# Cross attentions: the first score pair issued one step ahead, both maxima in a row, queries and keys in one DMA, denominators of four steps in one DMA

## The chip, the cores and the metric

The kernel runs on one core of one Trainium2 chip. The metric is the device time of one execution in microseconds, as the median of several. A core has TensorE (PE, with its weight loads shown apart as PEld), VectorE (DVE), ScalarE (ACT), GpSimd (POOL), and SyncE (SP), which issues nearly all DMAs here. Each engine takes its instructions in the order in which they are written and waits on semaphores.

## The reference

Two decoder layers on x of 64 sequences by 64 positions by 256 features. Each layer adds to x a self attention, a cross attention with a context of the same shape, and a mixture of experts, each behind a layer norm. The change touches the two cross attentions alone. Both take a sequence's 64 positions as channels (8 heads of 8) and its 256 features as the tokens that attend to one another:

```python
# layer 0 (q also gets rotary embedding, as does k)
q, k, v = Wq @ x + bq, Wk @ c + bk, Wv @ c + bv          # [64, 64, 256]
scores = q_h^T k_h / sqrt(8)                              # per sequence and head, 256 x 256
out = Wo @ (softmax(scores) @ v) + bo
# layer 1: q, k, v all from x; a feature attends only to features in its local band (64 wide);
# relu of the projected output times the context, then a last projection w_ct
x = x + out
```

## The kernel before

The kernel is a row of stages, each with a barrier at its end. Stage b is the first cross attention and stage e the second; `feature_attention_stage(core, second)` writes both. Its 32 pairs (two sequences each, one tile of 128 rows) have four steps each (`UNITS`), one for four heads of the pair, u = 0 to 3. A loop body holds two pairs.

For every step j:

- `scores` (L925), in two halves called duos, multiplies queries and keys of two heads into `ps_scores[duo]`. In stage e `scores_bands` (L906) first puts the mask of the band there.
- `maxima` (VectorE, L1204) takes the maximum of each row, one instruction a duo, into `mx`.
- `queries_and_maxima` (`QM`, L897 and L900) puts the queries and the turned maxima into `ps_small`; ScalarE's `keep_queries` (L1041) copies that to `qm`, which so holds the queries with their maximum as one more row.
- `scores_T` (`sT`, L943), again in two duos, multiplies keys by `qm` into the one buffer `ps_sT`, the scores less their maxima, keys in the rows. ScalarE's `exps` (L1045) writes `pT`, one instruction a duo, and frees the buffer. In stage e GpSimd's `cut_band` (L1128) then clears what lies outside the band.
- `values` (L958), one step later, multiplies `pT` by the values and a column of ones into `ps_out`; VectorE's `keep_outputs` (L1213) copies that to `raw`.

Once a pair: projections `Pk`, `Pq` (L881) and `V` (L889) of later pairs into `ps_small`, a single buffer; VectorE's `projected` (L1192 to L1197), ScalarE's `keep_v`; GpSimd's `split`, which cuts queries or keys into a rounded part `hi` and a rest `lo` (L1101 to L1110). SP's `move_operands` (L797) moves them into `qk`, where each head has three neighbouring rows (hi, lo, hi for one side, hi, hi, lo for the other), so that one product gives the full precision. The denominators come out of `raw` by DMA (`gather_denominators`, L813); ScalarE inverts them (`reciprocals`, logarithm L1052 and exponential L1055) in step 1, between the two exponentials of that step; SP spreads them back (`spread_reciprocals`, L822), `divide` (L777) multiplies, `output` (L968) projects in step 3 and `residual` (L1219) adds. Stage e has `relu`, `gate` and `gate_output` (`Z`, L975) on top.

The order is written out by hand in the `body` of each engine. TensorE's for one step was: `QM`, then duo 0 of the next step's scores, `sT` duo 0, `values` of the step before, a projection (u = 3: `Pk`, 0: `Pq`, 1: `V`), duo 1 of the next step's scores, `sT` duo 1. `QM` waits until both maxima are taken. SP's order for a pair was: keys of the next pair (12 moves), the next context (stage b), the gather of four DMAs, queries of the next pair (12 moves), the spread of four DMAs. `ps_small`, `ps_sT` and `ps_out` have one buffer each, `qk`, `raw`, `pT` two.

Of the kernel before, what the change touches and what calls it, by code (L numbers as in the profile page):

```python
# [12 lines left out]
F32 = mybir.dt.float32  # L13
# [7 lines left out]
P = 128  # L21
# [595 lines left out]
def project_step(kind):  # L617

    return {"Pk": 3, "Pq": 0, "V": 1}[kind]


def xattn_orders(second):

    small, scores, out = [("Pk", 0), ("Pq", 0), ("V", 0), ("Pk", 1)], [("S", 0, 0), ("S", 0, 1)], []
    for g in range(STEPS):
        p, u = divmod(g, UNITS)
        small += [("QM", g)]
        if u == 3 and p + 2 < PAIRS:
            small += [("Pk", p + 2)]
        if u == 0 and p + 1 < PAIRS:  # L630
            small += [("Pq", p + 1)]
        if u == 1 and p + 1 < PAIRS:
            small += [("V", p + 1)]
        if g + 1 < STEPS:
            scores += [("S", g + 1, 0), ("S", g + 1, 1)]
# [36 lines left out]
OPERAND_LOADS = 16 * UNITS * PARTS  # L672
# [9 lines left out]
def feature_attention_stage(core, second):  # L682
# [4 lines left out]
    with Stage(core, "e" if second else "b") as s:  # L687
# [27 lines left out]
        hi = [sb(f"hi{v}", [P, 2, E], F32R) for v in two]  # L715
        lo = [sb(f"lo{v}", [P, 2, E], F32R) for v in two]
# [6 lines left out]
        den = sb("den", [P, E])  # L723
        lnden = sb("lnden", [P, E])
        rec = sb("rec", [P, E])
# [12 lines left out]
        ops_loaded = [sem(f"ops_loaded{v}") for v in two]  # L738
# [33 lines left out]
        def divide(eng, c, at):  # L772
            pair, v = c.body * 2 + at, at % 2
            eng.wait_ge(rec_loaded, 64 * pair + 64)
# [7 lines left out]
        def _(sp):  # L782
# [6 lines left out]
            def move_operands(c, at, which):  # L789

                pair, v = c.body * 2 + at, at % 2
                waits_apart(sp, core.passed, (lo_ready, 2 * pair + (2 if which == 0 else 1)))
# [14 lines left out]
            def gather_denominators(c, at):  # L807
# [4 lines left out]
                for u in range(UNITS):  # L812
                    sp.dma_start(den[ROW * u:ROW * u + ROW, :], every_fourth_row(raw[v][:, u, :], 1))\  # L813
                      .then_inc(den_loaded, 16)

            def spread_reciprocals(c, at):
# [4 lines left out]
                for u in range(UNITS):  # L821
# [1722 lines left out]
```

## Time and profile before

| | us |
|---|---|
| median of 3 runs | 4843.34 (4841.78 to 4868.11) |
| profiled execution, its time | 4853.56 |
| profiled execution, its span | 4852.0 |
| stage b, from the first to the last score | 928 |
| stage e, from the first to the last score | 978 |
| TensorE busy | 4048.0 (83% of the span) |
| VectorE, ScalarE, GpSimd busy | 2197.9, 1719.4, 1293.8 |
| mean granted TensorE clock | 0.769 |

The span is from the first to the last instruction of the profiled execution. The granted clock is that of TensorE as a share of 2.4 GHz, 0.50 being 1.2 GHz; its matmuls take about twice as long there. A matmul's end is modelled, so that busy TensorE is not TensorE at its peak, and starts of instructions are better to compare than ends. In timelines the number in brackets is the idle time of that engine ahead of the instruction and what ended it.

### The profile page before, as it was taken

What the parts mean: (1) busy time and instruction counts of PE and PEld (TensorE: products, weight loads), DVE (VectorE), ACT (ScalarE), POOL (GpSimd) and SP (SyncE); (2) the same over time, 40 slices, a digit from 0 to 9 for tenths busy, and PEclk for the clock granted to TensorE, in tenths of its full rate; (3) what the DMA queues carried; (4) which work ended last, traced back from release to release, by engine and by line L of the source; (5) the groups of instructions that cost most, each with busy time, mean ns of one, the idle gap of its engine ahead of it and who ended that gap; (6) DMA issues with size and microseconds to landing.
All of it is one profiled execution on the core that took longest, in us unless ns stands there. A gap on an engine that the chain in (4) does not pass through costs nothing. (4 is left out here: it accounts for less than half of the span.)

```text
span 4852.0 us, 77828 instructions
## 1 busy us (share of the span) xinstructions
PE 4048.0 (83%) x25622; PEld 2767.0 (57%) x25622; DVE 2197.9 (45%) x3687; ACT 1719.4 (35%) x3254; POOL 1293.8 (27%) x2235
## 2 busy tenths in 40 slices
PE   5886888888869296999999999999688888888855
PEld 4564454554449264566666666666455555556855
DVE  7885455444433743444444344443344444443312
ACT  3443333333331010555555555553233333332111
POOL 1222122111210042322222222221344444441033
PEclk8886566666669555999999999998656666666977
DMA  1000111111110134100000000000111111112034
GB/s 45 0 0 13 39 40 41 42 41 41 40 38 29 55 95 116 49 0 0 0 0 0 0 0 0 0 0 1 39 39 38 38 38 38 38 38 68 24 119 132
DMA packets 181889, 166.66 MB, mean 34 GB/s; under 512 B 44706, under 2 KB 171310, under 8 KB 181792
## 3 DMA queue, kind: packets, MB, share of 16 engines
q1 hardware_dynamic: 173072, 145.58, 10.5%
q0 software_dynamic: 8720, 19.81, 1.5%
q8 instruction: 59, 0.97, 0.1%
q14 instruction: 38, 0.31, 0.0%
HBM read 67.05 MB, written 27.00 MB: 19 GB/s over the span
## 5 line engine op out<-in xcount | busy, mean ns | idle before, releaser
L2011 PE MATMUL d_ps_chunk<-d_w_qkv,d_xT 128*128 128x512 f32 x1536 | 714.7, 599 | 0.6 <-ACT d_xT L2094 0.6
L2213 DVE TENSOR_REDUCE d_ss<-d_sq 128x4 f32<-128x512 f32 x256 | 175.3, 685 | 767.0 <-ACT d_sq L2115 767.0
L1128 POOL TENSOR_SCALAR_AFFINE_SELECT e_pT<-e_pT 128x128 f32<-128x128 f32 (+1 forms) x1024 | 336.7, 365 | 496.1 <-ACT e_pT L1045 491.0
L2011 PEld LDWEIGHTS d_ps_chunk<-d_w_qkv,d_xT 128*128 128x128 f32 x1536 | 276.0, 191 | 258.5 <-issue 251.9
L1204 DVE TENSOR_REDUCE b_mx<-b_ps_scores 128x4 fp32r<-128x1024 f32 x256 | 313.2, 1224 | 238.3 <-PE b_ps_scores L925 230.8
L1204 DVE TENSOR_REDUCE e_mx<-e_ps_scores 128x4 fp32r<-128x768 f32 x256 | 245.3, 958 | 365.3 <-PE e_ps_scores L925 363.6
L1045 ACT ACTIVATE b_pT<-b_ps_sT 128x1024 f32<-128x1024 f32 x256 | 261.7, 1022 | 367.4 <-PE b_ps_sT L943 367.4
L1045 ACT ACTIVATE e_pT<-e_ps_sT 128x768 f32<-128x768 f32 x256 | 207.2, 810 | 453.6 <-PE e_ps_sT L943 453.6
L2175 POOL TENSOR_SCALAR d_ms<-d_ss 128x4 f32<-128x4 f32 x256 | 49.5, 193 | 996.7 <-DVE d_qk L2221 625.1
L2111 ACT ACTIVATE d_raw<-d_ps_chunk 128x512 f32<-128x512 f32 x256 | 153.0, 598 | 426.5 <-PE d_ps_chunk L2011 426.1
L2051 PEld LDWEIGHTS d_ps_heads<-d_pn,d_vv 64*128 64x128 f32 x2048 | 246.5, 195 | 98.6 <-issue 73.3
L2051 PE MATMUL d_ps_heads<-d_pn,d_vv 64*128 64x64 f32 x2048 | 264.0, 283 | 5.5 <-DVE d_pn L2234 4.2
L2177 POOL TENSOR_TENSOR d_rr<-d_ms,d_power 128x4 f32<-128x4 f32 x256 | 258.2, 1009 | 21.4
L925 PE MATMUL e_ps_scores<-e_qk 32*128 32x192 f32 x1024 | 167.1, 417 | 82.9 <-ACT e_pT L1045 65.6
L958 PE MATMUL b_ps_out<-b_pT,b_vw 128*32 128x256 f32 x2048 | 231.8, 598 | 0.6 <-DVE x_rows L1219 0.6
L906 PE MATMUL e_ps_scores<-e_band,e_ident_r 128*128 128x384 f32 x512 | 229.8, 544 | 0.0
L2059 PE MATMUL d_ps_one<-d_w_out,d_oT 128*128 128x256 f32 x1024 | 228.9, 382 | 0.8 <-ACT d_oT L2132 0.8
L2059 PEld LDWEIGHTS d_ps_one<-d_w_out,d_oT 128*128 128x128 f32 x1024 | 196.2, 192 | 40.9 <-issue 15.3
L2226 DVE RECIPROCAL d_rden<-d_ps_sd 128x512 f32<-128x512 f32 x64 | 214.4, 3351 | 0.0
L925 PEld LDWEIGHTS e_ps_scores<-e_qk 32*128 32x128 f32 x1024 | 111.2, 267 | 180.9 <-issue 90.4
L925 PE MATMUL b_ps_scores<-b_qk 32*128 32x256 f32 x1024 | 173.0, 429 | 45.7 <-ACT b_pT L1045 33.6
L777 POOL TENSOR_TENSOR b_on<-b_raw,b_rec_rows 128x1024 f32<-128x1024 f32 x32 | 75.2, 2350 | 502.4 <-DMA b_rec_rows<-b_rec 485.6
(299 smaller groups left out, 7616.9 us busy)
## 6 DMA issues: line engine op xcount, KB each, us to landing
b_qk<-b_hi SPq DMA_DIRECT2D x512, 32.0 KB, 1.9
e_qk<-e_hi SPq DMA_DIRECT2D x512, 32.0 KB, 1.9
e_w_gu<-in_moe_w_gu SPq DMA_DIRECT2D x32, 352.0 KB
b_qk<-b_lo SPq DMA_DIRECT2D x256, 32.0 KB, 1.9
moe_rows<-s_rows SPq DMA_DIRECT2D x64, 128.0 KB, 2.0
e_qk<-e_lo SPq DMA_DIRECT2D x256, 32.0 KB, 1.9
d_w_qkv<-in_L1a_w_qkv SPq DMA_DIRECT2D x12, 512.0 KB, 9.3
e_w_gu<-in_moe_w_gu SPq DMA_DIRECT2D x8, 768.0 KB
```

What stands on the lines that cost most here:

```text
L906: pe.matmul(slot[:, 0:2 * KW], ident_r[:, :], band[:, :, :].rearrange("p h k -> p (h k)"), start=True, stop=False, skip_group_check=True)
L925: mm = pe.matmul(ps_scores[duo][:, m, half * KW:(half + 1) * KW], qk[v][r, u, 0, half * P:(half + 1) * P], qk[v][r, u, 1, base(half):base( ...
L958: mm = pe.matmul(ps_out[ROW * n:ROW * n + ROW, base(half):base(half) + KW], vw[v][:, half, b, 4 * grp + n, :], pT[j % 2][:, n, half * KW:( ...
L1045: act.activation(pT[j % 2][:, 2 * duo:2 * duo + 2, :], ps_sT[:, :, 0:2 * KW], ACT.Exp, scale=X_SCALE).then_inc(exp_ready, 1)
L1128: cut = pool.affine_select(cols, cols, [[0, 2], [step, count]], ALU.is_ge, 0.0, base=64 if (half, first) == (0, 0) else 0, channel_multipl ...
L1204: dve.tensor_reduce(rows[:, :, 2 * duo:2 * duo + 2, MAX_ROW], ps_scores[duo][:, :, 0:2 * KW].rearrange("p m (h k) -> p h m k", h=2), AX.X, ...
L2011: mm = pe.matmul(ps_chunk[c % 2][:, :], xT[q.parity][:, k, :], w_qkv[:, k, c * CHUNK:(c + 1) * CHUNK], start=(k == 0), stop=(k == 1))
L2051: mm = pe.matmul(slot[:, (h - 8 * part) * N:(h - 8 * part + 1) * N], vv[q.parity][t, h, :], pn[t, h, :], start=True, stop=True)
L2059: mm = pe.matmul(ps_one[:, 0:E], oT[:, h, :], w_out[:, h, :], start=(h == 0), stop=(h == D_H - 1))
L2177: pool.tensor_tensor(rr[c % 2][:, :], ms[c % 2][:, :], power[:, :], ALU.pow).then_inc(rr_ready, 1)
L2213: dve.tensor_reduce(ss[c % 2][:, :], sq[c % 2][:, :, :], AX.X, ALU.add).then_inc(ss_ready, 1)
L2226: dve.reciprocal(rden[:, 8 * part:8 * part + 8, :], ps_sd[part][:, :, :]).then_inc(sd_freed, 1)
```

## The change

TensorE issues duo 0 of the step after next and duo 1 of the next step, so that both score duos of step j + 1 are out early in step j. VectorE takes both maxima in a row at the head of a step. The projections move: `V` in step 0 (for the next pair), `Pk` and `Pq` in steps 1 and 2 (for the pair after that); `normalise` moves from step 2 to step 0, `keep_v` from step 1 to step 0, in stage e `divide` from step 2 to step 3. `hi` and `lo` become one tile `parts` with three slots, each of which holds queries and keys side by side, so that one DMA moves both (12 a pair in place of 24), and `split` writes the rounded part twice. Each step's operands have a semaphore of their own. The gather and the spread are one DMA each, on 32 partitions of 4 x 256 columns in place of 128 partitions of 256; logarithm and exponential of the denominators have that shape, too. SP's order for a pair is: the next context (stage b), the gather, operands of steps 0 and 1, the spread, operands of steps 2 and 3. Ahead of the loop, `Pq` of the second pair and the operands of the second pair come on top.

```diff
 def xattn_orders(second):
-    small, scores, out = [("Pk", 0), ("Pq", 0), ("V", 0), ("Pk", 1)], [("S", 0, 0), ("S", 0, 1)], []
+    small = [("Pk", 0), ("Pq", 0), ("V", 0), ("Pk", 1), ("Pq", 1)]
+    scores, out = [("S", 0, 0), ("S", 0, 1), ("S", 1, 0)], []
...
-OPERAND_LOADS = 16 * UNITS * PARTS
+OPERAND_LOADS = 16 * PARTS
...
-        hi = [sb(f"hi{v}", [P, 2, E], F32R) for v in two]
-        lo = [sb(f"lo{v}", [P, 2, E], F32R) for v in two]
+        parts = [sb(f"parts{v}", [P, PARTS, 2, E], F32R) for v in two]
...
-        den = sb("den", [P, E])
-        lnden = sb("lnden", [P, E])
-        rec = sb("rec", [P, E])
+        den = sb("den", [P // 4, UNITS, E])
+        lnden = sb("lnden", [P // 4, UNITS, E])
+        rec = sb("rec", [P // 4, UNITS, E])
...
-            def move_operands(c, at, which):
+            def move_operands(c, at, units):
...
-                for u in range(UNITS):
-                    for part, source in enumerate((hi, lo, hi) if which == 0 else (hi, hi, lo)):
-                        sp.dma_start(every_fourth_row(qk[v][:, u, which, :].bitcast(F32), part),
-                                     source[v][ROW * u:ROW * u + ROW, which, :].bitcast(F32))\
-                          .then_inc(ops_loaded[v], 16)
+                for u in units:
+                    for part in range(PARTS):
+                        sp.dma_start(every_fourth_row(qk[v][:, u, :, :].bitcast(F32), part),
+                                     parts[v][ROW * u:ROW * u + ROW, part, :, :].bitcast(F32))\
+                          .then_inc(ops_loaded[v][u], 16)
...
-                for u in range(UNITS):
-                    sp.dma_start(den[ROW * u:ROW * u + ROW, :], every_fourth_row(raw[v][:, u, :], 1))\
-                      .then_inc(den_loaded, 16)
+                sp.dma_start(den[:, :, :], every_fourth_row(raw[v][:, :, :], 1)).then_inc(den_loaded, 16)
...
             def body(c):                                        # SP
                 for at in two:
-                    if not (is_last(c) and at == 1):
-                        move_operands(c, at + 1, 1)
...
                     if not (is_first(c) and at == 0):
                         gather_denominators(c, at - 1)
-                    if not (is_last(c) and at == 1):
-                        move_operands(c, at + 1, 0)
-                    if not (is_first(c) and at == 0):
+                        if not (is_last(c) and at == 1):
+                            move_operands(c, at + 1, (0, 1))
                         spread_reciprocals(c, at - 1)
+                        if not (is_last(c) and at == 1):
+                            move_operands(c, at + 1, (2, 3))
...
-                if u == 0 and duo == 0:
-                    pe.wait_ge(ops_loaded[v], 2 * OPERAND_LOADS * (c.body + at // 2 + 1))
+                if duo == 0:
+                    pe.wait_ge(ops_loaded[v][u], OPERAND_LOADS * (c.body + at // 2 + 1))
...
 @@ TensorE, body @@
                    queries_and_maxima(c, j)
                     if more:
-                        scores_bands(c, j + 1, 0)
+                        scores_bands(c, j + 1, 1)
+                        scores(c, j + 1, 1)
                     scores_T_room(c, j, 0)
-                    if more:
-                        scores(c, j + 1, 0)
                     scores_T(c, j, 0)
                     if not (is_first(c) and j == 0):
                         values(c, j - 1)
-                    if u == 3 and not is_last(c):
+                    if u == 0 and not (is_last(c) and at == 1):
+                        project_v(c, at + 1)
+                    if u == 1 and not is_last(c):
                         project(c, "Pk", at + 2)
-                    if u == 0 and not (is_last(c) and at == 1):
-                        project(c, "Pq", at + 1)
-                    if u == 1 and not (is_last(c) and at == 1):
-                        project_v(c, at + 1)
-                    if more:
-                        scores_bands(c, j + 1, 1)
+                    if u == 2 and not is_last(c):
+                        project(c, "Pq", at + 2)
+                    if yet_more:
+                        scores_bands(c, j + 2, 0)
                     scores_T_room(c, j, 1)
-                    if more:
-                        scores(c, j + 1, 1)
                     scores_T(c, j, 1)
+                    if yet_more:
+                        scores(c, j + 2, 0)
...
-                pool.tensor_copy(hi[v][:, which, :], src[:, which, :]).then_inc(hi_ready, 1)
+                for part in ((0, 2) if which == 0 else (0, 1)):
+                    last = pool.tensor_copy(parts[v][:, part, which, :], src[:, which, :])
+                last.then_inc(hi_ready, 1)
...
 @@ VectorE, body @@
                    if more:
                         maxima(c, j + 1, 0)
+                        maxima(c, j + 1, 1)
                     if not (is_first(c) and j == 0):
                         keep_outputs(c, j - 1)
...
-                    if more:
-                        maxima(c, j + 1, 1)
-                    if second and u == 2 and not (is_first(c) and at == 0):
+                    if second and u == 3 and not (is_first(c) and at == 0):
                         divide(dve, c, at - 1)
-                    if u == 2 and not is_last(c):
+                    if u == 0 and not is_last(c):
                         normalise(c, at + 2)
```

## Rows read from the trace of the kernel before

**Rows 1.** Stage windows: stretch, length, busy us (instructions) of each engine, clock, DMA share, GB/s.

```profile
488.00:1416.00 928.00, 768.68 (x5074) 464.28 (x5076) 460.47 (x655) 347.93 (x508) 185.43 (x214) 0.63 0.15 39
...
3428.00:4406.00 978.00, 826.02 (x5493) 543.47 (x5493) 407.91 (x623) 308.78 (x535) 421.86 (x1164) 0.62 0.14 38
```

**Rows 2.** Waits in stage b: engine, tile, line, releaser: us, times, longest.

```profile
PE b_ps_small L897 <- DVE b_mx L1204: 122.2, 111, 2.4
```

**Rows 3.** Waits in stage e.

```profile
PE e_ps_small L897 <- DVE e_mx L1204: 54.3, 85, 1.1
...
PE e_ps_scores L925 <- ACT e_pT L1045: 65.6, 15, 5.4
...
ACT e_lnden L1052 <- DMA e_den<-e_raw: 84.0, 30, 6.0
```

**Rows 4.** Timeline of b at 1.2 GHz, TensorE: start, us, instruction, idle before.

```profile
802.23 0.58 PE L897 MATMUL b_ps_small<-b_qk,b_ident_r 128*128 128x256 f32 x1 [0.90 <-DVE b_mx L1204]
...
811.26 0.58 PE L897 MATMUL b_ps_small<-b_qk,b_ident_r 128*128 128x256 f32 x1
...
826.02 0.58 PE L897 MATMUL b_ps_small<-b_qk,b_ident_r 128*128 128x256 f32 x1 [0.97 <-DVE b_mx L1204]
...
832.10 0.58 PE L897 MATMUL b_ps_small<-b_qk,b_ident_r 128*128 128x256 f32 x1 [0.90 <-DVE b_mx L1204]
```

**Rows 5.** Timeline of b at 2.4 GHz.

```profile
839.83 0.38 PE L897 MATMUL b_ps_small<-b_qk,b_ident_r 128*128 128x256 f32 x1 [0.59 <-DVE b_mx L1204]
...
840.41 0.38 ACT L1041 ACTIVATE b_qm<-b_ps_small 128x256 fp32r<-128x256 f32 x1 [1.14 <-PE b_ps_small L900]
...
840.85 0.50 PE L943 MATMUL b_ps_sT<-b_qm,b_qk 32*128 32x256 f32 x4
...
841.39 1.02 ACT L1045 ACTIVATE b_pT<-b_ps_sT 128x1024 f32<-128x1024 f32 x1 [0.60 <-PE b_ps_sT L943]
...
843.35 0.50 PE L925 MATMUL b_ps_scores<-b_qk 32*128 32x256 f32 x4
...
845.71 0.38 PE L897 MATMUL b_ps_small<-b_qk,b_ident_r 128*128 128x256 f32 x1 [1.62 <-DVE b_mx L1204]
```

**Rows 6.** Timeline of e at 1.2 GHz, TensorE.

```profile
3921.71 0.58 PE L897 MATMUL e_ps_small<-e_qk,e_ident_r 128*128 128x256 f32 x1
...
3929.49 0.58 PE L897 MATMUL e_ps_small<-e_qk,e_ident_r 128*128 128x256 f32 x1 [0.71 <-DVE e_mx L1204]
...
3937.27 0.66 PE L897 MATMUL e_ps_small<-e_qk,e_ident_r 128*128 128x256 f32 x1
```

**Rows 7.** Timeline of e, the gather and the logarithm.

```profile
3901.19 2.40 SPq L813 DMA_DIRECT2D e_den<-e_raw  x4
...
3904.86 0.42 ACT L1052 ACTIVATE e_lnden<-e_den 128x256 f32<-128x256 f32 x1 [5.98 <-DMA e_den<-e_raw]
```

**Rows 8.** Timeline of e at 2.4 GHz.

```profile
3890.16 0.39 PE L897 MATMUL e_ps_small<-e_qk,e_ident_r 128*128 128x256 f32 x1
...
3895.10 0.39 PE L897 MATMUL e_ps_small<-e_qk,e_ident_r 128*128 128x256 f32 x1 [0.91 <-DVE e_mx L1204]
...
3896.72 0.48 PEld L958 LDWEIGHTS e_ps_out<-e_pT,e_vw 128*32 128x32 f32 x16 [0.22 <-POOL e_pT L1128]
```

**Rows 9.** Windows of 1 us in e, columns as in rows 1.

```profile
3901.00:3902.00 1.00, 0.06 (x1) 0.00 (x0) 0.38 (x3) 0.00 (x0) 0.00 (x0) 0.99 0.23 62
...
3920.00:3921.00 1.00, 1.00 (x6) 0.59 (x6) 0.45 (x1) 0.73 (x1) 0.27 (x2) 0.50 0.00 0
```

**Rows 10.** Transfers: tile, queue, count, KB each, median us to landing.

```profile
moe_rows<-s_rows SPq DMA_DIRECT2D x64, 128.0 KB, 2.0
...
d_w_qkv<-in_L1a_w_qkv SPq DMA_DIRECT2D x12, 512.0 KB, 9.3
```

**Rows 11.** Groups by line in stage e: GpSimd's copy, busy us, mean ns.

```profile
L1108 POOL CAST e_hi<-e_rope 128x256 fp32r<-128x256 f32 x61 | 24.3, 398 | 60.0 <-DVE e_rope L1192 55.7 <-DMA e_qk<-e_hi 2.2 <-DMA e_qk<-e_lo 2.0
```

**Rows 12.** Timeline at the start of b, TensorE's first scores.

```profile
487.82 0.81 PE L925 MATMUL b_ps_scores<-b_qk 32*128 32x256 f32 x8 [11.51 <-DMA b_qk<-b_hi]
```

More of the change, by code:

```diff
@@ L627, in xattn_orders @@
         small += [("QM", g)]
-        if u == 3 and p + 2 < PAIRS:
+        if u == 0 and p + 1 < PAIRS:
+            small += [("V", p + 1)]
+        if u == 1 and p + 2 < PAIRS:
             small += [("Pk", p + 2)]
[L630 to L633, printed above, removed]
+        if u == 2 and p + 2 < PAIRS:
+            small += [("Pq", p + 2)]
         if g + 1 < STEPS:
-            scores += [("S", g + 1, 0), ("S", g + 1, 1)]
+            scores += [("S", g + 1, 1)]
+        if g + 2 < STEPS:
+            scores += [("S", g + 2, 0)]
         if g >= 1:
@@ L737, in feature_attention_stage @@
         ctx_loaded = [sem(f"ctx_loaded{v}") for v in two]
-        ops_loaded = [sem(f"ops_loaded{v}") for v in two]
+        ops_loaded = [[sem(f"ops_loaded{v}_{u}") for u in range(UNITS)] for v in two]
         xn_ready, summed, hi_ready, lo_ready = [sem(x) for x in ("xn_ready", "summed", "hi_ready", "lo_ready")]
@@ L773, in divide @@
             pair, v = c.body * 2 + at, at % 2
-            eng.wait_ge(rec_loaded, 64 * pair + 64)
+            eng.wait_ge(rec_loaded, 16 * pair + 16)
             if not (is_first(c) and at == 0):
@@ L840, in body @@
                         next_context(c, at + 1)
-            move_operands(Clock(orders, 0), 0, 1)
-            move_operands(Clock(orders, 0), 0, 0)
+            move_operands(Clock(orders, 0), 0, range(UNITS))
+            move_operands(Clock(orders, 0), 1, range(UNITS))
             bodies(sp, body)
@@ L1011, in _ @@
             project(first, "Pk", 1)
-            for duo in two:
-                scores_bands(first, 0, duo)
-                scores(first, 0, duo)
+            project(first, "Pq", 1)
+            for step, duo in ((0, 0), (0, 1), (1, 0)):
+                scores_bands(first, step, duo)
+                scores(first, step, duo)
             bodies(pe, body)
@@ L1066, in body @@
                     exps(c, j, 0)
-                    if u == 1 and not (is_last(c) and at == 1):
+                    if u == 0 and not (is_last(c) and at == 1):
                         keep_v(c, at + 1)
@@ L1105, in split @@
                 if not (is_first(c) and at < 2):
[L1106 to L1108 removed]
+                    for u in range(UNITS):
+                        waits_apart(pool, core.passed, (ops_loaded[v][u], OPERAND_LOADS * (c.body + at // 2)))
+                for part in ((0, 2) if which == 0 else (0, 1)):
+                    last = pool.tensor_copy(parts[v][:, part, which, :], src[:, which, :])
+                last.then_inc(hi_ready, 1)
                 pool.wait_ge(hi_ready, number + 1)
[L1110 to L1111 removed]
+                pool.tensor_tensor(parts[v][:, 1 if which == 0 else 2, which, :], src[:, which, :],
+                                   parts[v][:, 0, which, :].bitcast(F32), ALU.subtract).then_inc(lo_ready, 1)
                 pool.wait_ge(lo_ready, number + 1)
@@ L1136, in body @@
                         cut_band(c, j, 0)
-                    if u == 0 and not (is_last(c) and at == 1):
-                        split(c, at + 1, 0)
+                    if u == 1 and not is_last(c):
+                        split(c, at + 2, 1)
+                    if u == 2 and not is_last(c):
+                        split(c, at + 2, 0)
                     if not second and u == 2 and not (is_first(c) and at == 0):
                         divide(pool, c, at - 1)
-                    if u == 3 and not is_last(c):
-                        split(c, at + 2, 1)
                     if second:
@@ L1150, in _ @@
             split(Clock(orders, 0), 1, 1)
+            split(Clock(orders, 0), 1, 0)
             bodies(pool, body)
@@ L1253, in _ @@
             projected(first, "Pk", 1)
+            projected(first, "Pq", 1)
             for duo in two:
```

29 lines of the change are left out of this document (11 added, 18 removed).

## Prediction

> **What bounds the kernel now.** I read the stage windows first, then the list of waits of each of the two stages, then the timeline of a few steps at each TensorE clock, last the transfers. The windows [rows 1] show the two stages that the diff touches: b takes 928 us and e 978 us, so with 32 pairs each a pair costs 29.0 and 30.56 us. TensorE is busy 768.7 and 826.0 us of them, 24.0 and 25.8 us a pair, at a mean granted clock of 0.63 and 0.62; no other engine is busy for half of a stage. So TensorE's own order sets the pace. Its clock stands at one of its two levels, 1.2 or 2.4 GHz, and is mostly the lower.
>
> The waits say where TensorE stands. In b it is 122.2 us for VectorE's maxima [rows 2], the most of its idle time; in e 54.3 us for the maxima and 65.6 us for the exponentials [rows 3]. The second kind begins elsewhere: ScalarE waits 84.0 us in e for the denominators [rows 3]. The timeline shows why [rows 7]: SP issues the four gathers only at 3901.19, behind twelve operand moves, the logarithm stands 5.98 us for them, and the exponential, `sT` and TensorE stand behind it.
>
> **TensorE's work at the two clocks.** In b at 1.2 GHz a step without projection is 5.18 us (826.02 to 832.10 less 0.90 idle), and the step with `Pk` and the output product is 9.03 us, 3.85 more, with no idle at all [rows 4]. Taking `Pq` as half of that (1.9) and `V` as 1.2 by estimate, a pair is 4 x 5.18 + 3.85 + 1.9 + 1.2 = 27.7 us. At 2.4 GHz the step with `Pq` is 5.88 less 1.62 idle = 4.26 [rows 5], 0.60 of 7.1, so a pair is 16.6. In e the step with `Pq` is 7.07 at the low clock (7.78 less 0.71), that with `V` and `Z` 7.78 [rows 6]; one product instead of two makes a projection 0.95, so a plain step is 6.1, the step with `Pk` and output 8.95, the pair 29.9 us. At the high clock the step with `Pq` is 4.94 less 0.91 = 4.03 [rows 8], 0.57 of it: 17.0 a pair. From the busy 24.0 and 25.8 us, the share of a pair's work that ran at the high clock is (27.7 - 24.0) / (27.7 - 16.6) = 0.33 in b, and 0.32 in e.
>
> **The change part by part.**
>
> *First pair one step ahead, maxima in a row.* No product is added. Before, a step's second pair was issued just ahead of its last `sT`, and the next `QM` waited out the 1.2 us maximum. Now both pairs of the next step are out once `QM` and one pair of this step are, and the maxima have most of a step. I take both waits for maxima, 122.2 and 54.3 us, as gone. The cover is `sT`, values and projection, at least 3 us at either clock; were it gone, the 1.2 us would be back.
>
> *Projections moved.* `V`, `Pk`, `Pq` sit in steps 0, 1, 2, the output product alone in step 3. Same work. `normalise` comes a step ahead of `Pk` instead of right before it.
>
> *Operands in one DMA for queries and keys.* 24 issues a pair become 12, four gathers and four spreads become one each. An issue is 0.6 us (2.40 for four [rows 7]), so SP is busy some 9 us a pair instead of 20, and the gather stands first in SP's order. SP now holds the operands of the next pair behind the gather; units 0 and 1 land some 9 us into the pair and are first read at the end of its third step (13 us or more), so that costs nothing. TensorE waits for each unit by itself: at the start of b the first scores stood 11.51 us for all 24 moves [rows 12]. Now three are enough, against one more projection ahead: 8 us saved a stage, 16 in all.
>
> *One copy more on GpSimd* for each split, 0.40 us [rows 11]. In b the cover is GpSimd's idle time. In e the split stands ahead of the second band cut, which the values wait for; at the high clock that wait is already 0.22 us [rows 8]. With 0.5 us more of work and steps some 0.5 shorter I take 1.2 us in the two steps with a split; bounds 0.22 and 1.2.
>
> *Logarithm and exponential of 1024 columns on 32 partitions.* The trace has 256 columns on 128 partitions at 0.42 us [rows 7] and 1024 on 128 at 1.02 [rows 5]. Columns set the time in both, so I take 1.02 (bounds 0.42 and 1.02), 1.2 us more a pair for the two. In b's step 1 at the high clock ScalarE then needs 0.44 (from the query copy's start to `sT`), 0.54, 1.02, 2 x 1.04, 1.02 [rows 5] = 5.1 us, up to 1 us more if the gather, behind VectorE's residual, is late. At the low clock TensorE's own 7.1 us covers it. The other steps at the high clock: from the query copy to `sT` 0.44, through values and `Pq` to 843.35 2.50, `sT` and exponential 0.54 + 1.02 = 4.5; some 3.9 with `V`, 4.25 with the output product. A pair in b: 3.9 + 6.1 + 4.5 + 4.25 = 18.7 us. In e: 17.0 + 2 x 1.2 = 19.4.
>
> *One gather of 128 KB.* A transfer of 128 KB lands in 2.0 us, one of 512 KB in 9.3 [rows 10]. By size I take 2.0; the upper end is a rival below.
>
> **The sum.** With 0.5 us a pair for what still rubs, a pair is 28.2 (b) and 30.4 (e) at the low clock, 18.7 and 19.4 at the high one. What decides is the share of the work at the high clock. It falls after a stand: it is 0.99 in the microsecond up to 3902, in which TensorE begins to stand for the late denominators, and still 0.50 from 3920 to 3921, when TensorE is long busy again, 1.00 of the time [rows 9]. So busy time alone does not bring it up. What rose before were stretches of values and projection in one go, and those are as many as before; the stands that end the high clock are fewer, but b keeps one a pair in step 1 and e two short ones. So I let the shares rise moderately, to 0.40 and 0.48. b: 0.60 x 28.2 + 0.40 x 18.7 = 24.4, 4.6 less, 147 us. e: 0.52 x 30.4 + 0.48 x 19.4 = 25.1, 5.45 less, 174 us. With the 16, 337 us. The profiled execution took 4853.6 us for a span of 4852.0; 4853.6 - 337 = 4516, and as the median shown lies 10 us below it, **4505 us**.
>
> **The rivals.**
>
> *The waits go, the clock's shares stay* (0.33, 0.32): b 25.1, e 26.9 us a pair, 126 + 117 + 16 = 259 us: 4585. For it: the stretches ahead of a rise are unchanged. Against: fewer stands. Chance 0.20, from 4560 to 4650.
>
> *The high clock all through*: 330 + 357 + 16 = 703 us: 4140. For it: no stand longer than about 2 us should be left. Against: [rows 9], and b's step 1. The Trainium skill, "TensorE: Matmul & The Clock Gate", Part 1, says that the clock is throttled by default and that sustained activity releases it; by that rule stages without gaps would run at 2.4 GHz and give this rival's time. This case's trace does not fully agree: a busy share of 1.00 stayed at 0.50. Chance 0.17 for below 4400.
>
> *The work stays at the low clock*, the ends of the waits being too short to matter: 28.2 and 30.4 a pair, 26 + 5 + 16 = 47 us: 4797. Chance 0.09 for 4650 to 4800. This is also the case where the change does little of what it says: at the low clock TensorE is already nearly full.
>
> *Slower: the single gather lands late.* Its 32 rows of 4 KB could move as the 512 KB transfer does, 9.3 us instead of 2.0. ScalarE's logarithm stands in its queue ahead of the second exponential, so `sT`, the next query copy and TensorE follow, as at 3904.86. 7.3 us late less 2.0 us of slack at the low clock (7.1 against 5.1) is 5.3 us, 64 times, 339 us: 4585 + 339 = 4924. It decides from 4.0 us a pair (259 / 64), a landing of about 8 us. Against it: the 2.0 us row. Chance 0.05, with 0.02 for what I have not seen.
>
> **How the numbers follow.** The forecast (4400 to 4560, its own range) has 0.47. The range 4310 to 4660 adds the unchanged shares, the nearer part of the high clock and the edge of the low one, about 0.8 together. Half a per cent, 24 us, is about what a measurement of this kernel can tell from no change. Faster by more than that: 0.47 + 0.20 + 0.17 + 0.07 of the low clock = 0.91; the same 0.03; slower 0.06.
>
> **What would show it.** In the profile after: TensorE's wait for the maxima under 20 us in each stage; the logarithm's wait for the gather under 15 us in e, its mean near 1.02 us; the first scores some 8 us earlier after the constants; the granted clock near 0.66 in b and 0.70 in e, with stretches at 1.00 longer than before. A lasting wait of the values for GpSimd in e, or of ScalarE in b's step 1, sizes those two terms. I am wrong if VectorE, with both maxima ahead of all else, makes TensorE wait for something new, or if the clock goes to either level for good.

## The result and the profile after

The changed kernel takes 4532.97 us (median of 3 runs, 4523.47 to 4542.39) against 4843.34: ratio 0.934, 95% interval 0.930 to 0.938. The forecast was 4505. The profiled execution took 4542.39 us, 311 less than that of before. From the first to the last score, b went from 921.2 to 842.5 us (79 less; 147 forecast) and e from 976.5 to 756.9 (220 less; 174 forecast); the 928 and 978 us of the table before are the windows of [rows 1], which end a little behind the last score. So the sum came out nearly right over two errors of opposite sign, and that is luck.

Stage windows of the changed kernel, columns as in [rows 1]:

```profile
484.00:1332.00 848.00, 792.15 (x5044) 467.54 (x5042) 456.44 (x654) 384.33 (x504) 207.37 (x277) 0.54 0.16 44
3333.00:4094.00 761.00, 643.93 (x5495) 412.45 (x5494) 410.78 (x623) 343.82 (x535) 430.63 (x1228) 0.78 0.18 49
```

Against [rows 1], the granted clock of e went up from 0.62 to 0.78, but that of b went down from 0.63 to 0.54. TensorE is busy 93% of b, more than before, and nearly always at 1.2 GHz. Its waits in b, then those of e (engine, tile, line, releaser: us, times, longest):

```profile
PE b_ps_out L960 <- POOL b_on L774: 28.0, 29, 2.1
...
PE b_ps_small L889 <- DVE b_rope L1193: 17.7, 60, 0.6
...
PE b_ps_small L889 <- DVE b_mx L1200: 1.0, 2, 0.6
...
ACT b_lnden L1045 <- DMA b_den<-b_raw: 0.4, 1, 0.4
...
PE e_ps_out L950 <- POOL e_pT L1123: 112.5, 88, 2.0
```

The same waits for GpSimd in the kernel before, b and e:

```profile
PE b_ps_out L968 <- POOL b_on L777: 0.6, 1, 0.6
...
PE e_ps_out L958 <- POOL e_pT L1128: 6.3, 21, 0.8
```

The maxima's 122.2 us [rows 2] are 1.0, and e's 54.3, 65.6 and 84.0 us [rows 3] are gone. What stands now, next to 17.7 us in b for VectorE's rotation, are two waits for GpSimd: in b the output product for the divided tile, in e the values for the cleared band. In the kernel before, GpSimd split queries and keys in steps 0 and 3; the splits moved with the projections, so that the queries' split now stands in step 2, ahead of b's divide. The timeline shows both waits behind `split`. First b at 2.4 GHz:

```profile
799.63 0.74 POOL L1102 CAST b_parts<-b_full 128x256 fp32r<-128x256 f32 x2 [0.48 <-POOL b_full L1094]
...
800.45 0.73 POOL L1105 TENSOR_TENSOR b_parts<-b_full,b_parts 128x256 fp32r<-128x256 f32 x1
...
801.42 2.34 POOL L774 TENSOR_TENSOR b_on<-b_raw,b_rec_rows 128x1024 f32<-128x1024 f32 x1 [0.25 <-POOL b_parts L1105]
...
803.82 1.09 PE L960 MATMUL b_ps_out<-b_on,b_w_o 128*64 128x256 f32 x8 [2.14 <-POOL b_on L774]
```

And 1-us windows of the same stretch:

```profile
802.00:803.00 1.00, 0.00 (x0) 0.00 (x0) 0.00 (x0) 0.73 (x1) 1.00 (x1) 1.00 0.00 0
...
805.00:806.00 1.00, 1.00 (x7) 0.87 (x7) 0.77 (x2) 0.38 (x1) 0.00 (x0) 0.53 0.00 0
806.00:807.00 1.00, 1.00 (x12) 0.70 (x12) 0.49 (x3) 0.13 (x1) 0.00 (x0) 0.50 0.00 0
```

The product could have gone out near 801.7; it stands 2.14 us for a divide of 2.34 us that began when the split had ended. Just behind that stand the clock goes from 1.00 to 0.50, and the windows of b show the next stretch at 1.00 only from 1017. In e, timeline and windows in the same way:

```profile
3809.43 0.86 PE L950 MATMUL e_ps_out<-e_pT,e_vw 128*32 128x192 f32 x16 [1.60 <-POOL e_pT L1123]
...
3811.70 0.81 ACT L1038 ACTIVATE e_pT<-e_ps_sT 128x768 f32<-128x768 f32 x1 [3.02 <-PE e_ps_sT L935]
...
3811.94 0.74 POOL L1102 CAST e_parts<-e_rope 128x256 fp32r<-128x256 f32 x2 [1.36 <-DVE e_rope L1188]
...
3812.77 0.72 POOL L1105 TENSOR_TENSOR e_parts<-e_rope,e_parts 128x256 fp32r<-128x256 f32 x1
...
3813.74 2.46 POOL L1123 TENSOR_SCALAR_AFFINE_SELECT e_pT<-e_pT 128x128 f32<-128x128 f32 x8 [0.24 <-POOL e_parts L1105]
...
3815.05 1.01 PE L950 MATMUL e_ps_out<-e_pT,e_vw 128*32 128x192 f32 x16 [1.74 <-POOL e_pT L1123]
```

```profile
3814.00:3815.00 1.00, 0.00 (x0) 0.00 (x0) 0.00 (x0) 0.16 (x1) 1.00 (x5) 1.00 0.00 0
3815.00:3816.00 1.00, 0.95 (x17) 0.43 (x17) 0.00 (x0) 0.00 (x0) 1.00 (x4) 0.81 0.00 0
3816.00:3817.00 1.00, 1.00 (x10) 0.56 (x6) 0.89 (x2) 0.00 (x0) 0.20 (x1) 0.50 0.00 0
```

GpSimd waits 1.36 us for the rotated queries, then splits, then cuts, though the exponentials that it cuts were written by 3812.51 (3811.70 and 0.81). The values stand 1.74 us, and the clock falls behind that; the stand of 1.60 us a step earlier, for the cut of that step, did not end it.

### The profile page after: what moved, and what is told of

Same layout as the page of the kernel before. It is cut to its first block and busy times, and to the rows that moved or that the text cites. A ratio compares the mean times of both kernels' runs of the same rounds, so it can differ in the third digit from the quotient of the medians.

```text
span 4540.8 us, 77089 instructions
## 1 busy us (share of the span) xinstructions
PE 3896.0 (86%) x25621; PEld 2643.7 (58%) x25622; DVE 2197.9 (48%) x3687; ACT 1795.8 (40%) x3254; POOL 1324.2 (29%) x2363
## 5 line engine op out<-in xcount | busy, mean ns | idle before, releaser
L1123 POOL TENSOR_SCALAR_AFFINE_SELECT e_pT<-e_pT 128x128 f32<-128x128 f32 (+1 forms) x1024 | 322.1, 353 | 232.1 <-ACT e_pT L1038 217.6
L950 PE MATMUL e_ps_out<-e_pT,e_vw 128*32 128x192 f32 x2048 | 142.8, 409 | 114.1 <-POOL e_pT L1123 112.9
L1094 POOL TENSOR_TENSOR b_full<-b_rope 128x256 f32<-128x256 f32 x64 | 46.5, 727 | 576.9 <-DVE b_rope L1193 576.9
L935 PE MATMUL b_ps_sT<-b_qm,b_qk 32*128 32x256 f32 x1024 | 196.6, 478 | 6.2 <-ACT b_qm L1034 4.2
L917 PE MATMUL b_ps_scores<-b_qk 32*128 32x256 f32 x1024 | 195.4, 479 | 1.4 <-DVE b_mx L1200 1.4
L898 PE MATMUL e_ps_scores<-e_band,e_ident_r 128*128 128x384 f32 x512 | 194.4, 468 | 0.0
```

The lines of the kernel that those rows point to most:

```text
L898: pe.matmul(slot[:, 0:2 * KW], ident_r[:, :], band[:, :, :].rearrange("p h k -> p (h k)"), start=True, stop=False, skip_group_check=True)
L917: mm = pe.matmul(ps_scores[duo][:, m, half * KW:(half + 1) * KW], qk[v][r, u, 0, half * P:(half + 1) * P], qk[v][r, u, 1, base(half):base( ...
L935: mm = pe.matmul(ps_sT[:, m, half * KW:(half + 1) * KW], qk[v][r, u, 1, half * P:(half + 1) * P], qm[r, base(half):base(half) + KW], start ...
L950: mm = pe.matmul(ps_out[ROW * n:ROW * n + ROW, base(half):base(half) + KW], vw[v][:, half, b, 4 * grp + n, :], pT[j % 2][:, n, half * KW:( ...
L1123: cut = pool.affine_select(cols, cols, [[0, 2], [step, count]], ALU.is_ge, 0.0, base=64 if (half, first) == (0, 0) else 0, channel_multipl ...
```

## The experiments

Theory A: the removed stands matter mostly through the clock, and the two waits for GpSimd are what keeps it down. Rival: each wait is worth its own length, and the clock takes no part. A second question came from the trace of after, in which scores and `sT` interleave (below). First to last score and mean granted clock of each stage (the clock over the stage's window, which ends some us behind the last score):

| kernel | median us | ratio to before (95%) | b us, clock | e us, clock |
|---|---|---|---|---|
| before | 4843.34 | 1 | 921.2, 0.63 | 976.5, 0.62 |
| after | 4532.97 | 0.930 to 0.938 | 842.5, 0.54 | 756.9, 0.78 |
| e1_same_rows | 4603.3 | 0.948 to 0.951 | 820.7, 0.62 | 832.7, 0.68 |
| e2_other_rows | 4814.4 | 0.991 to 0.994 | 901.6, 0.68 | 957.9, 0.63 |
| e3_no_lead | 4788.91 | 0.986 to 0.990 | 942.5, 0.58 | 907.6, 0.69 |
| e4_gather_last | 4697.63 | 0.966 to 0.969 | 845.7, 0.54 | 912.3, 0.64 |
| e5_cut_first | 4402.58 | 0.904 to 0.909 | 846.0, 0.53 | 619.1, 0.94 |
| e6_divide_first | 4377.55 | 0.900 to 0.905 | 672.8, 0.82 | 756.7, 0.79 |
| e7_both | 4233.29 | 0.870 to 0.876 | 676.6, 0.82 | 621.9, 0.94 |
| e8_four_gathers | 4562.06 | 0.940 to 0.945 | 833.4, 0.55 | 782.2, 0.72 |
| e9_exp_later | 4167.72 | 0.858 to 0.861 | 618.4, 0.89 | 621.3, 0.94 |
| e10_both_same_rows | 4375.52 | 0.898 to 0.910 | 742.6, 0.70 | 676.4, 0.87 |
| e11_gather_first | 4968.17 | 1.023 to 1.026 | 972.5, 0.70 | 1041.6, 0.65 |
| e12_project_early | 4139.09 | 0.853 to 0.856 | 581.3, 0.94 | 616.0, 0.96 |

**Undoing the lead.** From the changed kernel:

```diff
-                        scores_bands(c, j + 1, 1)
-                        scores(c, j + 1, 1)
+                        scores_bands(c, j + 1, 0)
                     scores_T_room(c, j, 0)
+                        scores(c, j + 1, 0)
...
+                        scores(c, j + 1, 1)
                     scores_T(c, j, 1)
-                        scores(c, j + 2, 0)
...
                         maxima(c, j + 1, 0)
-                        maxima(c, j + 1, 1)
```

> The changed kernel with the scores back where the kernel before issues them (first pair ahead of the first transposed pair, second pair ahead of the second, no pair a step ahead, the two maxima apart), while the projections' new places, the single DMAs and the two-pair-ahead split stay. Theory A (lead and maxima in a row remove the waits, row overlap and clock do the rest): the wait of the first small matmul for the maxima is back, 100 to 140 us in stage b and 40 to 70 in e, no overlap of the two kinds, so 4680 to 4780 us. Rival B (DMAs and moved projections are the gain): 4530 to 4580. Rival C (the lead alone is the whole gain): 4820 to 4870.

4788.91: A's direction, 9 us over its range. The list of waits in b has the maxima back at the length of [rows 2]; in e they are back, too (63.8 us), but there the product of the outputs also waits for VectorE's divide, which it hardly did before or after, so e does not show the lead alone. First b, then e:

```profile
PE b_ps_small L887 <- DVE b_mx L1199: 119.6, 98, 2.5
...
PE e_ps_out L958 <- DVE e_on L772: 56.2, 30, 2.1
```

**The gather's place.** First behind the operands in the changed kernel:

```diff
-                        gather_denominators(c, at - 1)
-                            move_operands(c, at + 1, (0, 1))
+                            move_operands(c, at + 1, range(UNITS))
+                        gather_denominators(c, at - 1)
                         spread_reciprocals(c, at - 1)
-                            move_operands(c, at + 1, (2, 3))
```

> The changed kernel with the gather of the denominators moved behind the twelve operand DMAs on SyncE's queue (operands, gather, spread, instead of gather, two units, spread, two units). Theory A (the single gather issued first is what removed ScalarE's 84 us wait for the denominators in stage e): the wait is back at 2 to 4 us a pair where the operands go out late, 60 to 130 us in e and little in b, 4580 to 4660 us. Rival B (one DMA in place of four lands in time wherever it stands): ScalarE's wait under 15 us and 4518 to 4548.

4697.63, 165 us more and beyond A's range; b is the same, e 155 us longer. Waits of e:

```profile
ACT e_lnden L1043 <- DMA e_den<-e_raw: 137.7, 30, 7.1
PE e_ps_sT L933 <- ACT e_qm L1032: 99.1, 30, 6.5
```

TensorE stands 99.1 us behind it and 61 less for GpSimd (51.4 for 112.5); what is left of the 155 comes with the clock, 0.64 for 0.78. Then the gather first, alone, in the kernel before:

```diff
+                        gather_denominators(c, at - 1)
                         move_operands(c, at + 1, 1)
...
-                        gather_denominators(c, at - 1)
```

> The kernel before with one thing of the change alone: on SyncE's queue the gather of the denominators (still four DMAs) stands ahead of the operands and the context. Everything else as before. Theory A (in stage e the late gather is a stand of 6 us a pair in step 1, and it goes; the waits for the maxima stay): ScalarE's 84 us of waits for the denominators fall under 20 and TensorE's 65.6 us for the exponentials under 10, e is 60 to 130 us shorter, b the same within 15 us, 4710 to 4790 us against 4843. Rival B (the gather helps only together with the removed waits for maxima): 4800 to 4850. Rival C (the operands, now behind the gather, land late for the next pair's first scores): slower than 4860.

4968.17, slower, as rival C has it. SyncE's queue in e, then TensorE's waits in b and e:

```profile
3912.60 2.41 SPq L813 DMA_DIRECT2D e_den<-e_raw  x4
3915.38 1.14 SPq L797 DMA_DIRECT2D e_qk<-e_hi  x2
...
3930.03 0.59 SPq L797 DMA_DIRECT2D e_qk<-e_hi  x1
```

```profile
PE b_ps_scores L925 <- DMA b_qk<-b_hi: 168.9, 31, 11.5
...
PE e_ps_scores L925 <- DMA e_qk<-e_hi: 140.2, 29, 12.3
```

The 24 issues behind the gather take until 3930.6, and the next pair's scores wait for the last. What A says of the denominators holds: ScalarE's wait for them and TensorE's for the exponentials are gone from e's list, so the late gather was their cause. But the gather can stand first only with more of the change. Half the issues and a wait for each unit by itself would both make room for it; no run has one of them alone.

**The denominators' shape**, as before with the new order:

```diff
-        den = sb("den", [P // 4, UNITS, E])
+        den = sb("den", [P, E])
...
-                sp.dma_start(den[:, :, :], every_fourth_row(raw[v][:, :, :], 1)).then_inc(den_loaded, 16)
+                for u in range(UNITS):
+                    sp.dma_start(den[ROW * u:ROW * u + ROW, :], every_fourth_row(raw[v][:, u, :], 1))\
+                      .then_inc(den_loaded, 16)
```

and so the spread, logarithm and exponential.

> The changed kernel with the denominators as before: four gathers, four spreads, 128 partitions of 256 columns; the gather keeps its place ahead of the operands. Theory A (the single DMA is what brings the denominators in time, three issues of 0.6 us less): the logarithm waits some 1 to 2 us a pair in e, which ends the high clock once more a pair, 4560 to 4640 us. Rival B (the place of the gather does it, the number of DMAs does not matter): 4510 to 4550. Rival C (the shape costs more than the DMAs save, 0.42 against 1.04 us for each of the two instructions of ScalarE): step 1 of b gets 1.2 us shorter, 4440 to 4510.

4562.06, 29 us more in the medians, the low end of A's range (14 in the profiled executions: e 25 longer, b 9 shorter). But the logarithm's wait is only 4.6 us in e, not A's 1 to 2 us a pair; the granted clock of e is 0.72 for 0.78. Which stand costs that clock stays open. The single DMA is worth little by itself.

**GpSimd's order.** In e both cuts ahead of the split (e5), in b the divide ahead of the split (e6), each alone, and then both as here (e7):

```diff
                         cut_band(c, j, 0)
+                        cut_band(c, j, 1)
+                    if not second and u == 2 and not (is_first(c) and at == 0):
+                        divide(pool, c, at - 1)
                     if u == 1 and not is_last(c):
                         split(c, at + 2, 1)
                     if u == 2 and not is_last(c):
                         split(c, at + 2, 0)
-                    if not second and u == 2 and not (is_first(c) and at == 0):
-                        divide(pool, c, at - 1)
-                    if second:
-                        cut_band(c, j, 1)
```

> The changed kernel with GpSimd in stage e clearing both halves of the band before it splits queries or keys (the split stood between the two). Theory A (the 112.5 us that TensorE's values wait for GpSimd in e are the split ahead of the second cut, at the high clock): the wait falls under 30 us, the stands that end the high clock go with it, and e is 60 to 110 us shorter, 4420 to 4475 us against 4533. Rival B (the wait is GpSimd's own cut, not the split): the wait stays over 80 us and the time within 20 us. Rival C (the later split makes the operands late): a new wait of the scores for operands, 4540 or more.

> The changed kernel with GpSimd in stage b dividing before it splits in step 2 (it split first). Theory A (b is kept at the low clock by the one stand a pair in step 3, where the output product waits 28.0 us in all for the divided tile): the wait goes under 5 us, the high clock lasts longer, the granted clock of b rises above 0.58 from 0.54 and b is 40 to 90 us shorter, 4440 to 4495. Rival B (the stand is not what keeps the clock low): the 28 us go, the clock stays at 0.53 to 0.56, 4500 to 4530. Rival C (the reciprocals are spread too late to divide earlier): GpSimd waits for the spread and the split is late, 4533 or more.

> The changed kernel with both orders on GpSimd changed (cuts before the split in stage e, divide before the split in stage b). Theory A (each stage is slowed by its own stand behind the split, and by nothing that the stages share): the two gains add, 130 and 155 us off 4533, so 4230 to 4265 us, with b near 673 and e near 619 from first to last score. Rival B (the chip grants the clock over a longer account, so that a fast b costs a fast e): e is longer than 650 us again, 4280 or more.

4402.58 and 4377.55, both faster than A's ranges, and 4233.29, in A's. Each works in its own stage alone, and they add (130 and 155 apart, 300 together). Stage windows, e of the first and b of the second:

```profile
3336.00:3961.00 625.00, 541.56 (x5505) 353.44 (x5508) 404.36 (x623) 347.09 (x537) 449.49 (x1230) 0.94 0.23 60
```

```profile
483.00:1161.00 678.00, 588.31 (x5039) 345.20 (x5037) 447.53 (x653) 383.87 (x504) 205.62 (x277) 0.82 0.21 55
```

In b the wait of the product for the divide is gone from the list; 28 us of waits were worth 170. TensorE's idle time in b even grew, from 56 us of the window (848.00 less 792.15) to 90 (678.00 less 588.31); its busy time fell by 204, with the granted clock at 0.82 for 0.54. So the wait was worth far more than its length, through the clock, and the rival falls. In e the values still wait 44.5 us for GpSimd (A said under 30), 92 times and at most 0.7 us; with the cut first, e's clock stays at 1.00 through most stands such as these on TensorE:

```profile
3510.24 0.86 PE L950 MATMUL e_ps_out<-e_pT,e_vw 128*32 128x192 f32 x16 [0.68 <-POOL e_pT L1123]
...
3522.26 1.09 PE L960 MATMUL e_ps_out<-e_on,e_w_o 128*64 128x256 f32 x8 [0.86 <-DVE e_on L774]
```

```profile
3523.00:3524.00 1.00, 1.00 (x9) 0.64 (x5) 0.00 (x0) 0.59 (x2) 1.00 (x4) 1.00 0.00 0
```

**What still took b's clock down** with both orders. TensorE and ScalarE of e6_divide_first around step 2 of a pair:

```profile
640.37 1.06 ACT L1048 ACTIVATE b_rec<-b_lnden 32x1024 f32<-32x1024 f32 x1
...
640.90 0.38 PE L889 MATMUL b_ps_small<-b_qk,b_ident_r 128*128 128x256 f32 x1 [0.63 <-DVE b_rope L1193]
...
641.33 1.00 ACT L1038 ACTIVATE b_pT<-b_ps_sT 128x1024 f32<-128x1024 f32 x1
...
642.64 0.50 PE L935 MATMUL b_ps_sT<-b_qm,b_qk 32*128 32x256 f32 x4 [0.75 <-ACT b_qm L1034]
```

```profile
643.00:644.00 1.00, 1.00 (x16) 0.47 (x16) 0.16 (x1) 0.81 (x1) 0.69 (x1) 0.54 0.47 148
```

Two short stands lie close together here: for the rotation, and for the query copy behind the denominators. Each has its experiment, the second on top of the first. ScalarE's exponential of the denominators goes to step 2 in b, while the logarithm stays:

```diff
                     keep_queries(c, j)
+                    if not second and u == 2 and not (is_first(c) and at == 0):
+                        reciprocals(c, at - 1)
...
-                        reciprocals(c, at - 1)
+                        logarithm(c, at - 1)
+                        if second:
+                            reciprocals(c, at - 1)
```

TensorE's values go behind the projections of steps 1 and 2 in b, and VectorE's `keep_outputs` behind `projected` in the same way:

```diff
+                    early = not second and u in (1, 2) and not is_last(c)
-                    if not (is_first(c) and j == 0):
+                    if not early and not (is_first(c) and j == 0):
                         values(c, j - 1)
...
                         project(c, "Pq", at + 2)
+                    if early:
+                        values(c, j - 1)
```

> Both GpSimd orders changed, and in stage b ScalarE's exponential of the denominators moved from step 1 (behind the logarithm) to step 2 (behind the query copy). Theory A (what still takes b's clock down once a pair is ScalarE in step 1, whose 2.1 us of logarithm and exponential hold up the next query copy): the granted clock of b rises over 0.90 from 0.82, b is 30 to 60 us shorter than with both orders alone, 4190 to 4220 us. Rival B (it is the wait of the queries for VectorE's rotation behind Pk, 0.6 us): within 10 us of both orders alone. Rival C (the spread comes too late for GpSimd's divide and the output waits again): 4270 or more.

> Both GpSimd orders, the later exponential, and in stage b the projections of steps 1 and 2 ahead of the values, with VectorE's rotation ahead of the copy of the outputs. Theory A (the 31 us a stage that the next queries wait for the rotation are on b's path): that wait goes under 8 us and b is 20 to 50 us shorter, 4115 to 4150 against 4168. Rival B (VectorE's maxima set the pace of b at the high clock, so the wait is only moved): within 12 us of 4168. Rival C (values and projection in this order end the high clock, as they raised it in the other): 4190 or more.

4167.72 (66 us off, more than A's 60, with b's clock at 0.89, just under A's 0.90) and 4139.09 (29 off, in A's range, with the clock at 0.94). The first shows that ScalarE's exponential was on b's path. The second is less clear, as the waits of b show in e9_exp_later and then in e12_project_early:

```profile
PE b_ps_small L889 <- DVE b_rope L1201: 31.6, 60, 0.6
...
PE b_ps_sT L935 <- ACT b_qm L1037: 29.9, 64, 1.2
```

The wait for the rotation is gone, but one for the query copy came in its place (2.0 us in e9_exp_later), and TensorE's idle time in b stays near 75 us (78 and 73). The gain is the clock's; whether it comes from the place of the stands or from the new order of the products isn't shown. The last kernel is 0.854 of the time before (0.853 to 0.856), the best version found.

**Two kinds of product at once.** A low-clock step of b in the changed kernel, TensorE:

```profile
809.78 0.58 PE L935 MATMUL b_ps_sT<-b_qm,b_qk 32*128 32x256 f32 x2
809.79 0.58 PE L917 MATMUL b_ps_scores<-b_qk 32*128 32x256 f32 x2
810.16 0.41 PE L935 MATMUL b_ps_sT<-b_qm,b_qk 32*128 32x256 f32 x2
810.17 0.41 PE L917 MATMUL b_ps_scores<-b_qk 32*128 32x256 f32 x2
810.58 0.58 PE L889 MATMUL b_ps_small<-b_qk,b_ident_r 128*128 128x256 f32 x1
```

Products of `sT` duo 1 and of the scores' duo 0, on different rows of TensorE, start 0.01 us apart; the next product starts 0.80 us after the first (809.78 to 810.58). In the kernel before, neighbours had the same rows and went one behind the other. Swapping the duos in the changed kernel undoes that alone; in the kernel before, it does that alone; on top of both GpSimd orders, it prices it at the high clock:

```diff
-    scores, out = [("S", 0, 0), ("S", 0, 1), ("S", 1, 0)], []
+    scores, out = [("S", 0, 1), ("S", 0, 0), ("S", 1, 1)], []
...
-                        scores(c, j + 1, 1)
+                        scores(c, j + 1, 0)
...
-                        scores(c, j + 2, 0)
+                        scores(c, j + 2, 1)
```

> The changed kernel with the order of the two score pairs of a step swapped: the pair on rows 64 to 127 is issued one step ahead and the pair on rows 0 to 63 at the head of the step, so that each score pair stands beside a transposed score pair on the same rows of TensorE. Lead, maxima in a row, single DMAs: all kept. Theory A (part of the gain comes from the two kinds of matmul running at the same time on different rows, 0.74 to 0.8 us for both instead of 1.15 to 1.2): the rows of the two kinds no longer interleave, each low-clock step is 0.35 to 0.45 us longer, about 55 us in stage b and 30 to 45 in e, so 4610 to 4640 us against 4533. Rival B (the gain is the removed maxima waits and the clock alone): within 15 us of the changed kernel, 4518 to 4548. Rival C (less work per time at high clock than at low: the clock gives it back): the PE busy of both stages rises but the granted clock rises too, 4540 to 4580.

> The kernel before with only the order of the two score pairs of a step swapped (rows 64 to 127 first): the score pair in front of each transposed pair then uses the other rows. No lead, maxima split as before, DMAs as before. Theory A: the two kinds interleave, 0.35 to 0.45 us less for each of the two places in a low-clock step, 60 to 110 us less than 4843 (4733 to 4783), with the 122 us of waits for the maxima in stage b still there or larger. Rival B: within 0.5% of 4843 (4819 to 4867), the rows one behind the other as before.

> Both GpSimd orders changed and the score pairs swapped, so that scores and transposed scores stand on the same rows again. Theory A (running on different rows at once saves TensorE 0.3 us a step at the high clock too): 20 to 45 us a stage, 4280 to 4340 us against about 4248. Rival B (at the high clock VectorE and ScalarE set the pace, not TensorE's products): within 15 us of it. Rival C (b gets a better clock on the same rows, as it did with the swap alone, 0.62 against 0.54): 4190 to 4235.

With the same rows again, the products at the same place of a low-clock step stand one behind the other:

```profile
827.42 0.79 PE L935 MATMUL b_ps_sT<-b_qm,b_qk 32*128 32x256 f32 x4
828.02 0.62 PE L917 MATMUL b_ps_scores<-b_qk 32*128 32x256 f32 x4
828.57 0.58 PE L889 MATMUL b_ps_small<-b_qk,b_ident_r 128*128 128x256 f32 x1
```

That is 1.15 us for the two (827.42 to 828.57), 0.35 more than 0.80. It is saved once a step: at a step's head, where `sT` follows the scores, both kernels take 1.27 us from the scores to the values. And little of it reaches the time of a pair: at the low clock a pair of b takes 27.75 us here (977.12 to 1004.87) and 27.41 in the changed kernel (830.25 to 857.66), as TensorE there stands longer for VectorE and GpSimd. This kernel takes 4603.3, 70 us more, 7 us under A's range, but not as A has it: e is 76 us longer, b 22 us shorter at a clock of 0.62 for 0.54. So in b the saved work was more than lost again in the clock; why the longer step lets the clock rise more often there isn't settled. With both GpSimd orders the same swap costs 142 us in the medians, more than A's 90 at most (117 between the profiled executions, with b 66 and e 55 longer). A pair of e at the high clock takes 19.49 us (3553.19 to 3572.68) for 19.04 (3430.87 to 3449.91 in e7_both), which is 14 us over 32 pairs; the rest of e's 55 comes with the clock, which falls, 0.82 to 0.70 in b and 0.94 to 0.87 in e. Why the order of these products acts on the clock isn't shown. In the kernel before, the overlap brings only 0.7%, between A and B: TensorE's busy time falls by 104 and 78 us (b's clock rose too, so not all of that is overlap), and waits take its place, the maxima's going from 122.2 [rows 2] to 159.2 us in b and those below in e, where [rows 3] has 65.6 and 84.0:

```profile
ACT e_lnden L1052 <- DMA e_den<-e_raw: 118.9, 30, 5.6
...
PE e_ps_scores L925 <- ACT e_pT L1045: 80.3, 28, 3.8
```

## Why the prediction was right, step by step

*Maxima and late gather.* Right: both kinds of wait are gone, and undoing the lead or the gather's place brings them back. What they are worth is more than their length: in e, undoing the lead (and with it the overlap) costs 151 us, the gather's place 155, together 306 against a whole gain of 220. They can't each own a part; either one undone takes e's clock down, to 0.69 and 0.64.

*Operands in one DMA.* Right: the first scores of b start 13.8 us after TensorE's first instruction of the stage (470.84 to 484.63), 22.3 before (465.55 to 487.82), 8.5 us for a forecast 8. "So that costs nothing", of the operands behind the gather, holds, but it hangs on the rest of the change: the gather first by itself is 2.5% slower.

*Logarithm and exponential, gather.* The two are 1.04 and 1.06 us for 1.02; the gather lands in 2.7 us (median in e) for 2.0, and ScalarE's logarithm hardly waits for it (0.4 us in b, once). The price in b's step 1 was there, but hidden behind a larger one until the divide was moved.

*One copy more on GpSimd* and *Projections moved* hold the step that failed. In e I took 1.2 us in two steps of each pair, 2.4; 112.5 us in all is 3.5 a pair, with stands of up to 2.0. In b, "the cover is GpSimd's idle time" was wrong, and so was "same work" of the projections: with `Pq` its split moved into step 2, the divide is queued behind it, the output product waits for that (0.6 us before, 28.0 after), and I did not list that queue. And I let such short stands cost only their length, while they end the high clock: the two orders together are worth 300 us (4532.97 to 4233.29).

*Pair prices.* b at the low clock is 27.4 us (output products at 830.25 and 857.66), waits for GpSimd included, for 28.2. That is two errors against each other: the overlap, which the prediction did not see, takes 0.35 us off each step, 1.4 a pair, and the stands for VectorE and GpSimd in that pair are 1.24 us (0.34, 0.23 and 0.67), where I put 0.5 for "what still rubs". The Trainium skill, "TensorE: Matmul & The Clock Gate", Part 3, says that small products on different row groups run at once; the rows above agree with starts 0.01 us apart. Stage e at the high clock is 19.0 us with the cut first (3503.22 to 3522.26 between its output products) for 19.4; that is partly luck, as the 19.4 holds 2.4 for the wait for GpSimd, which this order cuts to 1.4 (44.5 us in 32 pairs), while new waits for VectorE came up, 21.1 us for the divide and 15.6 for the rotation.

*The shares of the high clock.* I let both rise, to mean clocks near 0.66 and 0.70. They went to 0.54 and 0.78. In b this term is the mis-sized one: one stand of 2 us in step 3 a pair (I had named step 1) ended what high clock there was. In e the gain went beyond the forecast because the largest stand, the late gather, had cost more clock than I gave it: its place alone is worth 155 us. One sign of being wrong that I named is there in part: TensorE waits for something new of VectorE, the rotation, 17.7 us in b.

*The rival at the high clock all through* gave 4140 us; the last experiment, with clocks of 0.94 and 0.96, takes 4139.09. It is another kernel, with overlap and four changes of order that this sum did not price, so the closeness is chance. Of the rule of the Trainium skill cited there ("TensorE: Matmul & The Clock Gate", Part 1), that sustained activity releases the clock, these two stages show agreement once the stands at GpSimd, ScalarE and VectorE are out of the way, and disagreement in b of the changed kernel, where TensorE is busy 93% of the time at 0.54.

## What to carry to other kernels

When a wait is removed, list for every engine what stands next in its queue, and move work that nobody waits for behind work that TensorE waits for. Weigh a stand on TensorE by what the clock does behind it in the trace, not by its length: here 28 us of waits were worth 170. And try neighbouring small products on different rows: here that brought 0.7% by itself and 3% on top of the GpSimd orders, the latter more through the clock than through the 0.35 us (at 1.2 GHz) that it saves once a step.

## What was not expected of the hardware

Stands of 1.74 and 2.14 us on TensorE were followed by a fall from 2.4 to 1.2 GHz, and so were two of 0.63 and 0.75 us close together. The stand of 1.60 us that ended in e at 3809.43 was not, but another of 1.60 us was, at 3426.5 (first line below). Most single ones of 0.68 and 0.86 us were not; but in e5_cut_first the clock fell behind one of 0.68 us (ended at 3360.30), and at 3633.6, after 242 us at 2.4 GHz, with no stand longer than 0.56 us in the 9 us before (the other lines):

```profile
3425.67 0.86 PE L950 MATMUL e_ps_out<-e_pT,e_vw 128*32 128x192 f32 x16 [1.60 <-POOL e_pT L1123]
```

```profile
3633.60 1.51 PE L950 MATMUL e_ps_out<-e_pT,e_vw 128*32 128x192 f32 x16 [0.26 <-POOL e_pT L1123]
```

```profile
3634.00:3635.00 1.00, 1.00 (x16) 0.31 (x8) 0.20 (x1) 0.19 (x1) 0.91 (x2) 0.50 0.00 0
```

So the length of a stand alone does not tell; what else decides isn't shown. Two duos of products on 32 rows each, of different instructions on different rows, took 0.80 us together at 1.2 GHz and 1.15 one behind the other on the same rows.
